# The clip of the FFN weights beside the scan: GpSimd in place of VectorE

## The edit

The clip of a piece is issued by GpSimd in unit 3 of 7, behind its product of that unit, and no more by VectorE in unit 4. ScalarE's conversion to bf16 moves from unit 4 to unit 5. Operation, tile and semaphores are the same.

```diff
@@ act_program
-                if r == 4:
+                if r == 5:
                     act.wait_ge(s_pv, k + 1)
                     if k >= 2:
                         act.wait_ge(s_pst[k % 2], 16 * (k // 2))
@@ dve_program
-            k, r = divmod(u, PIECE_UNITS)
-            if k < len(PIECES) and r == 4:
-                dve.wait_ge(s_pa, k + 1)
-                dve.tensor_scalar(pr_f, pr_f, MAGIC - 128.0, MAGIC + 127.0, op0=OP.max, op1=OP.min
-                                  ).then_inc(s_pv, 1)
@@ pool_program
                 pool.tensor_tensor(r_tmp[v % 4][:, 0:t], r_h[v % 3][:, 0:t], b_C16[:, o:o + t], OP.mult
                                    ).then_inc(s_tmp, 1)
+            k, r = divmod(u, PIECE_UNITS)
+            if k < len(PIECES) and r == 3:
+                pool.wait_ge(s_pa, k + 1)
+                pool.tensor_scalar(pr_f, pr_f, MAGIC - 128.0, MAGIC + 127.0, op0=OP.max, op1=OP.min
+                                   ).then_inc(s_pv, 1)
```

## The program it belongs to

```python
x = x + ga * mamba(layernorm(x) * (1 + ca) + sa)      # selective scan: h = exp(dt*A)*h + dt*u*B; y = h.C
h = layernorm(x) * (1 + cb) + sb
def fixed_quant(x, width, frac_width):
    scale = 2.0 ** frac_width
    return clip(round(x * scale), -2**(width-1), 2**(width-1) - 1) / scale
# FFN: linear, relu, linear; activations quantised with (8, 4), weights and biases with (8, 6)
out = x + gb * ffn(h, w1, b1, w2, b2)
```

## The kernel as it stood

| | us |
|---|---|
| median of 3 runs | 4268.51 (4264.77 to 4275.08) |
| profiled execution, its own time | 4285.86 |
| its span, slowest core (all: 4248.2 to 4284.3) | 4284.3 |
| VectorE busy | 3605.4 (84%) |
| TensorE matmul busy | 2824.0 (66%) |
| ScalarE busy | 2592.4 (61%) |
| GpSimd busy | 2249.2 (52%) |

### Profiler output for the unedited kernel

One profiled execution on the slowest core, in us unless ns is written; L12 is line 12 of the kernel. 1 busy time (PEld: TensorE's weight loads), 2 busy tenths in 40 slices (PEclk: granted clock), 3 DMA queues, 4 the chain that ended last, 5 costly groups with the idle time before them and its releaser, 6 DMA issues.

```text
span 4284.3 us, 55840 instructions; the slowest of 8 cores (4248.2 to 4284.3 us)
## 1 busy us (share of the span) xinstructions
PE 2824.0 (66%) x11792; PEld 1076.1 (25%) x11792; DVE 3605.4 (84%) x3636; ACT 2592.4 (61%) x4372; POOL 2249.2 (52%) x1330
## 2 busy tenths in 40 slices
PE   3727557326647446657857588785768878796969
PEld 1202112002213112222312233231213323242424
DVE  1159797859899899989999899999999999999931
ACT  3367876736776766746566564656666464655632
POOL 1025454535555565556655566665556666565610
PEclk8958759558769558768979789897978988897989
DMA  9555447464335553383423436552343536353545
GB/s 176 148 156 160 135 136 197 132 132 136 125 112 164 140 128 119 103 269 99 149 89 113 157 109 196 173 166 76 108 150 118 187 96 190 122 161 126 159 139 158
DMA packets 245323, 611.59 MB, mean 143 GB/s; under 512 B 23904, under 2 KB 122688, under 8 KB 236672
## 3 DMA queue, kind: packets, MB, share of 16 engines
q1 hardware_dynamic: 238464, 579.40, 43.3%
q0 software_dynamic: 6528, 28.62, 4.6%
HBM read 499.96 MB, written 140.77 MB: 150 GB/s over the span
## 4 chain that ended last, share of the span: by engine, by line
PE 27%; issue 24%; DVE 18%; ACT 16%; DMA 9%; SPq 2%; POOL 1%; DVEq 1%; another core or an unknown queue 1%; ACTq 1%; POOLq 0%
DVE b_h L1064 10%; PE ps_w L1235 9%; ACT ps_dA L780 6%; DVE r_bt L1028 4%; PE ps_w L1249 4%; PE ps_w L1209 4%; PE ps_y L1278 3%; PE ps_w L1143 3%; DMA r_w<-wout_bf 2%; PE ps_w L1149 2%; DMA b_x<-w2T 2%; DMA b_x<-w1T 1%; ACT b_s L687 1%; POOL r_tmp L1331 1%; ACT b_u L683 1%
## 5 line engine op out<-in xcount | busy, mean ns | idle before, releaser
L1331 POOL TENSOR_TENSOR r_tmp<-b_h,b_C 128x1024 bf16<-128x1024 f32 (+1 forms) x1280 | 2224.1, 1738 | 1788.9 <-DVE r_bt L1028 1742.8
L1064 DVE TENSOR_TENSOR_SCAN b_h<-ps_dA,st_h,r_bt 128x1024 f32<-128x1024 f32 (+1 forms) x1280 | 2452.3, 1916 | 129.7 <-ACT st_h L794 112.1
L780 ACT ACTIVATE ps_dA<-r_g,c_A 128x1024 f32<-128x1024 bf16 (+1 forms) x1280 | 1207.9, 944 | 733.0 <-DVE b_h L1064 723.2
L1278 PE MATMUL ps_y<-r_tmp,c_eye 128*128 128x512 bf16 x2048 | 797.6, 460 | 828.5 <-POOL r_tmp L1331 677.8
L1028 DVE TENSOR_TENSOR r_bt<-r_g,b_B 128x1024 bf16<-128x1024 bf16 (+1 forms) x1280 | 754.0, 589 | 12.9 <-DMA b_B<-bc_hbm 12.6
L1278 PEld LDWEIGHTS ps_y<-r_tmp,c_eye 128*128 128x128 bf16 x2048 | 182.3, 101 | 1285.7 <-issue 1181.8
L1235 PE MATMUL ps_w<-b_t,r_w 128*128 128x512 bf16 x2048 | 488.6, 389 | 19.7 <-ACT b_t L733 18.9
L1249 PE MATMUL ps_w<-b_u,r_w 128*128 128x512 bf16 x2048 | 474.0, 381 | 0.2 <-DMA r_w<-w2q_bf 0.2
L1143 PE MATMUL ps_w<-b_u,r_w 128*128 128x512 bf16 x896 | 231.0, 404 | 84.6 <-DVE b_s L907 77.9
L1235 PEld LDWEIGHTS ps_w<-b_t,r_w 128*128 128x128 bf16 x2048 | 203.8, 100 | 276.4 <-issue 48.4
L752 ACT ACTIVATE b_u<-ps_w,c_b1h 128x512 bf16<-128x512 f32 x256 | 175.2, 684 | 149.8 <-PE ps_w L1235 149.2
(11 more groups left out here) (158 smaller groups left out, 2591.6 us busy)
## 6 DMA issues: line engine op xcount, KB each, us to landing
r_w<-w2q_bf SPq DMA_DIRECT2D x144, 512.0 KB, 4.2
r_w<-win_bf SPq DMA_DIRECT2D x112, 640.0 KB, 4.7
r_w<-w1q_bf SPq DMA_DIRECT2D x128, 512.0 KB, 3.9
r_g<-g_hbm SPq DMA_DIRECT2D x48, 1024.0 KB, 6.3
g_hbm<-b_u SPq DMA_DIRECT2D x128, 256.0 KB, 2.4
r_w<-wout_bf SPq DMA_DIRECT2D x64, 512.0 KB, 4.6
b_u<-xs SPq DMA_DIRECT2D x32, 512.0 KB, 7.7
g_hbm<-b_s SPq DMA_DIRECT2D x128, 128.0 KB, 3.9
```

Source lines behind the costliest of these rows:

```text
L780: act.activation(ps_dA[u % 2][:, 0:t], r_g[j % 2][:, 0:t], AF.Exp, scale=c_A[:, g * NS + n:g * NS + n + 1]).then_inc(s_dA, 1)
L1064: dve.tensor_tensor_scan(r_h[u % 3][:, 0:t], ps_dA[u % 2][:, 0:t], r_bt[u % 3][:, 0:t], st_h[:, col:col + 1], op0=OP.mult, op1=OP.add).the ...
L1278: mm = pe.matmul(ps_y[:, hh * 512:(hh + 1) * 512], c_eye[:], r_tmp[v % 4][:, hh * 512:(hh + 1) * 512], start=(n == 0), stop=False)
L1331: pool.tensor_tensor(r_tmp[v % 4][:, 0:t], r_h[v % 3][:, 0:t], b_C16[:, o:o + t], OP.mult).then_inc(s_tmp, 1)
```

## Timing with the edit

The kernel now needs 1.2% more time.

The change made the kernel slower: ratio to the kernel before 1.0116, 95% interval 1.0074 to 1.0159, which is 50 us (32 to 68) on 4268.5 us. The undisturbed runs took 4321.6 and 4323.4 us; the median of all six runs, 4449.3 us, is not a measure of the change, since in four of them the cores of one die ran at a lower granted clock, as happens in some runs of the kernel before too. The profiled execution took 4321.62 us, with spans of 4283.9 to 4320.1 us.

A forecast was written before the change was run, and what follows sets the result against it. VectorE was taken to set the pace from 930 us on, and before that to wait in part for others. 29 us gained less 19 us given back made 10 us, so 4258 us, with a range of 4236 to 4292 us.

The forecast's parts named there:

- VectorE sets the pace late, and most of its wait for ScalarE at the clip stays: From 930 us VectorE is busy 231 to 236 of 250 us; nearly all its 81 us wait at the clips stays.
- 29 us gained by taking the clip from VectorE: 64 clips, 47 us, leave VectorE: 20 us counted from 28 late pieces, 9 us from a third of the other 36.
- A GpSimd clip of 1.1 to 1.2 us, at most 2.1: Estimated price of each of 64 clips on GpSimd, with one input, from its 2.13 us two-input product.
- The clip runs past the scan's end, onto r_bt: 19 us given back: 0.95 us lost at about half the pieces where GpSimd's clip meets r_bt: 13 us late, 6 us early.
- The r_bt of 2.91 us: Trace example of r_bt meeting a GpSimd product before the change: 2.91 us instead of a mean of 0.71 us.
- ScalarE's later conversion costs nothing: Conversion one unit later delays the next piece's load, which has units to spare; given no cost.
- The way to the other side, near 4315 us, if the clip took 2.1 us and met most r_bt: Blocked r_bt costs 1.9 us against 0.73 saved, 1.2 us for some 40 pieces; slower by over 0.2%: chance 0.25.

## Looking back

### Why the prediction was wrong: a clip of 3.6 us, and the products queued behind it

**The main cause.** The kernel lost 1.16% (0.74 to 1.59) because GpSimd needs 3.62 us for the clip, longer than a whole scan of 2.34 us. GpSimd's product r_tmp, which belongs under the scan, comes late behind it and lies over VectorE's next product r_bt; an r_bt that meets it takes until the r_tmp is done and a little longer. (A unit is one scan with its r_bt and r_tmp; all 64 pieces of the weights lie in units 0 to 447.) In those units r_bt was held for 71 us instead of 8, on the mean of the eight cores, 63 of them beside an r_tmp. A kernel without any clip, in which one r_tmp for each piece was only made to wait for one r_bt more, lost 26 of the 44 us that the changed kernel loses against no clip in units 256 to 447, with the r_bt there at 147 us instead of 121 (158 in the changed kernel). So late r_tmp do more than half of it in these units without the clip's work.

Over all the kernels that were run the loss also follows the held r_bt. Against the kernel without a clip, r_bt was held for 4 us more where GpSimd clipped only 128 of the 1024 columns in unit 3, for 31 where it did so in unit 2, 43 with the delay alone, 50 with one operation of the clip's two, 56 with four parts of 128 columns, 64 in the changed kernel and 111 with four parts of 256. Units 0 to 447 took 2 us less, and then 15, 26, 27, 45, 58 and 86 us more. It does not follow the time that GpSimd spends in clips: the kernel with none at all lost 26 us, and 2.76 us for each piece cost 27.

The Trainium skill, "SBUF — State Buffer", section "SBUF: two separate sides", says that VectorE and GpSimd share a pair of ports, that a VectorE instruction with two inputs in SBUF contends for it with a GpSimd instruction that reads SBUF, and that the later one waits until the earlier is done. For r_bt beside r_tmp the trace agrees: the median held r_bt ends 0.28 us (512 columns) or 0.55 us (1024 columns) after the r_tmp. For r_bt beside the clip it mostly does not: an r_bt that began inside a clip of 3.95 us took 0.66 us, of 144 such r_bt 96 took under 0.75 us and 24 about 1.5 us, and only 8 of the 71 us fell there; the measurement decides.

**Point by point.**

- *VectorE sets the pace late, and most of its wait for ScalarE at the clip stays.* The wait did stay: with no clip anywhere, the 81 us of waiting at the clip showed up in front of the scan (86 us there became 190). That VectorE bounds the late stage in full was too much: in units 256 to 447 its waits in front of the scan, for ScalarE and for r_tmp, grew from 56 to 73 us when the clip was left out.
- *29 us gained by taking the clip from VectorE.* Right in sign, twice too large. Without a clip on either engine the units with pieces took 14 us less (10 in units 256 to 447, where 20 had been counted, and 4 in units 0 to 255, where 9 had been), and the kernel's ratio was 0.9973 (0.9947 to 0.9998), 12 us.
- *A GpSimd clip of 1.1 to 1.2 us, at most 2.1.* The step that failed. It was taken as about half of r_tmp's 2.13 us, for one input in place of two. It took 3.62 us, three times the estimate and 1.7 times the upper bound: one input with two operations costs more than two inputs with one (2.13 us). With one operation it still took 2.76 us.
- *The clip runs past the scan's end, onto r_bt: 19 us given back.* The kind of loss was right, the partner and the size were not. The r_bt that meets the clip itself, in unit 4 behind the clip of unit 3, was held for 9 us in all; the r_bt that meet the r_tmp queued behind the clip, in units 5, 6 and 0, for 20, 17 and 24 us. Against no clip, the units with pieces took 58 us more, three times the 19. The r_bt of 2.91 us that was taken as the example was such a case already: GpSimd, which was said to have nothing beside its products, issues 16 loads of weights from 1457 to 1521 us and waits for TensorE between them, and the r_tmp that this r_bt met (1521.61 to 1523.74 us) ended 5.3 us behind its scan.
- *ScalarE's later conversion costs nothing.* Nearly: moved alone, it gave 1.0029 (1.0006 to 1.0053), at most 23 us, while its trace shows no longer units. Where those us are, if they are real, stays open.
- *The way to the other side, near 4315 us, if the clip took 2.1 us and met most r_bt.* The time is close to what came out (4322 us), but in part by luck: the clip took 3.62 us, not 2.1, and what held r_bt was the late r_tmp and not the clip.

The sum as measured, in us of the units with pieces: 14 gained, 58 lost, 44 net; the ratio's 50 (32 to 68) agrees. What makes up the 32 us that the delay alone did not bring back (1390 against 1422.5 us) stays open. A shorter delay explains it at most in part: in units 0 to 255 r_tmp ended 139 us behind its scans in sum with the delay, against 219 us in the changed kernel, but in units 256 to 447 228 us against 175, and yet the changed kernel took 18 us longer there. In these 18 us r_bt has 11 (of the changed kernel's held r_bt there 4 us lie beside the clip alone) and VectorE's other work 4.

### What to carry to other kernels

Before work is moved to GpSimd, its instruction wants a measured price of the same form (operations, type, columns); a price derived from another form was off by three here, and a run of the kernel with that one instruction in it would have shown it. When two engines are timed so that one's instruction hides under the other's, the room for a guest is what is left between two such instructions (here the 0.7 us of r_bt, not the sum of GpSimd's idle time, 48% of the span): 0.63 us fitted, 1.06 us in each of four units and 2.76 us or 3.62 us in one did not. A wait put into such a queue can cost as work does: the same 0.63 us clip was free in unit 3 and cost 17 us one unit earlier, where GpSimd had to stand 187 us for its input. What matters is whether the next r_tmp comes late by it: in unit 3 GpSimd stood for 69 us as well, and its r_tmp did not. And a held instruction costs time only where its engine has none to give: with the delay alone, r_bt took 18 us more in units 0 to 255 and the stage took no longer, as VectorE waited that much less for ScalarE.

### What the runs showed of the hardware

- A GpSimd TENSOR_SCALAR with two operations on f32 took 0.63 us for 128 columns, 1.06 us for 256 and 3.62 us for 1024, about 3.3 ns a column and 0.2 us beside; with one operation 2.76 us for 1024. VectorE took 0.69 us at the median for the same tile of 1024 columns with two. The Trainium skill, "GPSIMD Engine Reference", section "Engine selection", calls one-input work on GpSimd roughly line-rate; here it was over five times slower than on VectorE, and the measurement decides.
- An r_bt on VectorE (two bf16 inputs in SBUF) took 0.66 to 0.68 us alone and up to 3.2 us beside one GpSimd product of 2.13 us; beside two in a row it took up to 5.6 us. With 1024 columns the median one ended 0.55 us after the product. The scan, with one input in PSUM and one in SBUF, took 2.34 us in every kernel, with GpSimd at work beside it or not.
- VectorE's own clip, with one input in SBUF, was once held too in the kernel before: 2.35 us instead of 0.69, beside an r_tmp from 1518.77 to 1520.90, ending 0.57 us after it (first two lines).
- In the kernel whose GpSimd clips in four parts of 256 columns, one such clip took 1.38 us instead of 1.06 us with an r_bt beside it, and that r_bt 0.88 us instead of 0.68 (the other lines): here each slows the other a little.

```profile
1518.77 2.13 POOL L1331 TENSOR_TENSOR r_tmp<-b_h,b_C 128x1024 bf16<-128x1024 f32 x1
...
1519.12 2.35 DVE L1044 TENSOR_SCALAR b_x<-b_x 128x1024 f32<-128x1024 f32 x1 [0.66 <-ACT b_x L808]
...
1500.17 1.06 POOL L1333 TENSOR_SCALAR b_x<-b_x 128x256 f32<-128x256 f32 x1
...
1503.51 1.38 POOL L1333 TENSOR_SCALAR b_x<-b_x 128x256 f32<-128x256 f32 x1
...
1503.90 0.88 DVE L1028 TENSOR_TENSOR r_bt<-r_g,b_B 128x1024 bf16<-128x1024 bf16 x1
```
